# Ordering the DRAM row buffers x1 and x3 by image, x, y in a two-layer metaformer kernel

## The chip, the cores and the metric

The kernel runs on one core of a Trainium2 chip. The metric is the device time of one execution in microseconds. The median of three runs of the kernel before is 9597.13 us (9574.89 to 9607.36).

## The reference

The input is x, f32 of shape 16 images, 128 channels, 128 by 128 positions. Two layers follow one another. Below, y is the slow position (rows of the image) and x the fast one, and a token is one position with its 128 channels.

```python
# layer 0
x = x + L0_conv(ln_c(x))                 # random-feature linear attention over the 16384 tokens of an image
t = tokens(x); t = t + L0_ffn(ln_t(t))   # t[b, y*128 + x, c]
# layer 1
x = x + L1_conv(ln_c(x))                 # dwconv(sign(x), w) + dwconv(x, sign(w)), 3x3, depthwise
t = tokens(x); t = t + L1_ffn(ln_t(t))
# ffn: each of 64 experts picks the 8 tokens of an image with the highest probability (softmax over tokens)
vals, idx = top_k(softmax(t @ gate_w.T + gate_b, over tokens), 8)
pooled = sum(t[idx] * vals);  out = gelu([pooled, 1] @ w1) ... @ w2
outputs[idx] += out * vals               # scatter-add into the picked tokens
```

The output has the layout of the input (image, channel, y, x).

## The kernel before

Two buffers in DRAM hold the state between the layers as rows of 128 f32 (512 B), one row a token: `scratch.x1` after the attention of layer 0 and `scratch.x3` after the convolution of layer 1. In both the row number is image * 16384 + y * 128 + x. Behind the 16 images each has spare rows, to which a scatter sends tokens that another pick has already written.

The kernel runs these parts in order, with a barrier between them:

- `keys` reads the input by 1 MB pieces (128 channels of 8 KB) and accumulates the attention context.
- `queries` reads the input again, makes the attention output and adds it. A step handles four y of an image (512 tokens). The result `qa_x1` has x on the partitions and four y beside one another. SyncE stores it to x1 (`image_rows`, line 740; the DMA at line 814), 512 DMAs of 256 KB. Eight buffers are in turn, and ScalarE waits for `stored` before it reuses one. The gate's scores of layer 0 are collected on the way and their eight best per quarter kept in `k.best` and `k.best_at`.
- `experts` (layer 0) merges the candidates in one VectorE chain (lines 1087 to 1140), works out each pick's row number in f32 (`cand_f`, `tok`), packs it by a DMA of SyncE, which waits for `step` 9, gathers the rows with GpSimd (line 1149, indirect, 64 DMAs of 128 rows), runs the expert networks, and scatters the sums back (line 1343).
- `convolve` works image by image with x on the partitions. `cv_x` holds two images. ScalarE issues the load of an image from x1 (line 1777) and the store of the one before to x3 (line 1769), each in 16 pieces (`pair`) of eight y, 512 KB a DMA, both by `image_of` (line 1615). An image is convolved in 32 chunks of four channels. For each chunk GpSimd normalises (lines 1932, 1934), ScalarE and VectorE split into f16 parts and signs (1731, 1732, 1870), TensorE multiplies by band matrices (1682), VectorE adds into `cv_x` (1816). SyncE loads the bands, 594 KB for two channels, from DRAM into four buffers (line 1650), 64 loads for each image. The statistics, powers, scaling and gate scores of the image before and the statistics of the next one are woven into the same loop, most of them in its first 25 chunks.
- `experts` (layer 1) does the same on x3.
- `to_channels` turns x3 into the layout of the output, 512 groups of four y (512 tokens). SyncE loads a group of 256 KB into one of eight buffers (line 2030), TensorE transposes four times (2043), VectorE and ScalarE take turns to copy (2056), and GpSimd stores 128 channels of 2 KB to `out` (line 2072). SyncE waits for `turned` before it loads a buffer again.

Before, the group load takes tokens as they lie, with p running over x:

```python
source = rows[0:nb * S, :].rearrange("(i r t p) d -> i r p t d", r=R, t=4, p=128)
```

Of the kernel before, what the change touches and what calls it, by code (L numbers as in the profile page):

```python
# [10 lines left out]
ALU = mybir.AluOpType  # L11
AX = mybir.AxisListType

NB, C, H, W = 16, 128, 128, 128
S = H * W
# [480 lines left out]
QUADS = 16  # L496
# [242 lines left out]

def image_rows(dram, nb):  # L740

    return dram[0:nb * S, :].rearrange("(b j q y x) d -> b j q x y d", b=nb, j=2, q=QUADS, y=4)


def queries(nc, sem, p, k, nb, scratch):
# [264 lines left out]
def experts(nc, sem, p, k, nb, layer, rows):  # L1010
# [4 lines left out]
    with ExitStack() as scope:  # L1015
        def sb(name, shape, dt=F32):
            return scope.enter_context(nc.sbuf_tensor(tag + name, shape, dt))

        cand = sb("cand", [64, nb, 64])
        cand_u = sb("cand_u", [64, nb, 64], U32)  # L1020
        cand_f = sb("cand_f", [64, nb, 64])
        half_top = sb("half_top", [64, 2, nb])
        group_u = sb("group_u", [64, nb, 64], U32)
        group_f = sb("group_f", [64, nb, 64])
        PICK = 3 + 2 * 64
        sums = sb("sums", [64, 2, nb])
        top = sb("top", [64, nb, 8])
        pos = sb("pos", [64, nb, 8], U32)
# [23 lines left out]
        loaded, step, es, packed, gathered, gstat, gdev, pooled = (  # L1052
            sem(tag + n) for n in ("loaded", "step", "es", "packed", "gathered", "gstat", "gdev", "pooled"))
# [7 lines left out]
        with nc.Block() as block:  # L1061
            @block.sync
            def _(sp):
                for hf in range(2):
                    part = slice(64 * hf, 64 * hf + 64)
                    sp.dma_start(cand[:, :, 32 * hf:32 * hf + 32], k.best[part, :, :]).then_inc(loaded, 16)
                    sp.dma_start(cand_u[:, :, 32 * hf:32 * hf + 32], k.best_at[part, :, :]).then_inc(loaded, 16)
                    sp.dma_start(sums[:, hf, :], k.total[part, :]).then_inc(loaded, 16)
                sp.dma_start(b1[:, :], p.weight1[layer][:, C, :]).then_inc(loaded, 16)
                sp.wait_ge(step, 9)  # L1070
                for hf in range(2):
                    part = slice(64 * hf, 64 * hf + 64)
                    sp.dma_start(at_f[part, :], tok2[:, hf, :, :].rearrange("p b q -> p (b q)")).then_inc(packed, 16)
                    sp.dma_start(wt[part, :], prob2[:, hf, :, :].rearrange("p b q -> p (b q)")).then_inc(packed, 16)
                sp.wait_ge(packed, 64)

            @block.scalar
            def _(act):
                act.wait_ge(step, 3)
                nc.scalar.activation(d2[:, :, :], d2[:, :, :], ACT.Exp)  # L1080
                nc.scalar.activation(prob[:, :, :], prob[:, :, :], ACT.Exp).then_inc(es, 1)

            @block.vector
            def _(dve):
                v = nc.vector
                dve.wait_ge(loaded, 16 * 7)
                for b in range(nb):
                    v.max(top[:, b, :], cand[:, b, :])

                v.tensor_scalar(group_u[:, :, :], cand_u[:, :, :], 0xFFFFFE00, None, ALU.bitwise_and).then_inc(gstat, 1)  # L1090
                dve.wait_ge(gstat, 1)
                v.tensor_copy(group_f[:, :, :], group_u[:, :, :])
                v.tensor_copy(cand_f[:, :, :], cand_u[:, :, :]).then_inc(gstat, 1)
                dve.wait_ge(gstat, 2)
                v.tensor_tensor(cand_f[:, :, :], cand_f[:, :, :], group_f[:, :, :], ALU.add).then_inc(step, 1)
                dve.wait_ge(step, 1)
                for hf in range(2):
                    last = v.tensor_reduce(half_top[:, hf, :], cand[:, :, 32 * hf:32 * hf + 32], AX.X, ALU.max)
                last.then_inc(gstat, 1)
                dve.wait_ge(gstat, 3)  # L1100
                for hf in range(2):
                    v.tensor_tensor(d2[:, hf, :], half_top[:, hf, :], top[:, :, 0], ALU.subtract)
                v.tensor_tensor(prob[:, :, :], top[:, :, :], top[:, :, 0:1].broadcast_to([64, nb, 8]), ALU.subtract)

                for n in range(8):
                    last = v.tensor_scalar(cand_f[:, :, 8 * n:8 * n + 8], cand_f[:, :, 8 * n:8 * n + 8],
                                           4096.0 * (n % 4) + 512.0 * (n // 4), None, ALU.add)
                last.then_inc(step, 1)
                dve.wait_ge(step, 2)
                for b in range(nb):  # L1110
                    v.max_index(pos[:, b, :], top[:, b, :], cand[:, b, :])
                    v.tensor_scalar(cand_f[:, b, :], cand_f[:, b, :], float(b * S), None, ALU.add)
                v.memset(tok[:, :, :], 0.0).then_inc(step, 1)
                dve.wait_ge(step, 3)
                v.tensor_copy(posf[:, :, :], pos[:, :, :]).then_inc(step, 1)
                dve.wait_ge(step, 4)
                pick = PICK - 2 * 64
                for q in range(64):
                    v.scalar_tensor_tensor(hit[:, :, :], posf[:, :, :], float(q), cand_f[:, :, q:q + 1].broadcast_to([64, nb, 8]),
                                           ALU.is_equal, ALU.mult).then_inc(gstat, 1)  # L1120
                    pick += 1
                    dve.wait_ge(gstat, pick)
                    v.tensor_tensor(tok[:, :, :], tok[:, :, :], hit[:, :, :], ALU.add).then_inc(gstat, 1)
                    pick += 1
                    dve.wait_ge(gstat, pick)
                dve.wait_ge(es, 1)
                v.tensor_tensor(tot[:, :, :], sums[:, :, :], d2[:, :, :], ALU.mult).then_inc(step, 1)
                dve.wait_ge(step, 5)
                v.tensor_tensor(d2[:, 0, :], tot[:, 0, :], tot[:, 1, :], ALU.add).then_inc(step, 1)
                dve.wait_ge(step, 6)  # L1130
                v.reciprocal(d2[:, 1, :], d2[:, 0, :]).then_inc(step, 1)
                dve.wait_ge(step, 7)
                v.tensor_tensor(prob[:, :, :], prob[:, :, :], d2[:, 1, :].rearrange("p (b a) -> p b a", a=1)
                                .broadcast_to([64, nb, 8]), ALU.mult).then_inc(step, 1)
                dve.wait_ge(step, 8)
                for hf in range(2):
                    for src, dst in ((tok, tok2), (prob, prob2)):
                        last = v.tensor_copy(dst[:, hf, :, :], src[:, :, :].rearrange("p b (q h) -> p h b q", h=2)[:, hf, :, :])
                last.then_inc(step, 1)
                v.tensor_tensor(sel[:, :], k.ident[:, 0:64], k.ident[:, 64:128], ALU.add)  # L1140
                v.memset(half[:, :], -0.5)
                dve.wait_ge(packed, 64)
                v.tensor_copy(at_u[:, :], at_f[:, :])

        with nc.Block() as block:
            @block.gpsimd
            def _(pool):
# [5 lines left out]
                gp = nc.gpsimd  # L1153
                pool.wait_ge(gstat, PICK + 1)
                gp.tensor_tensor(w[:, 0, :], bn[:, :, 1], bn[:, :, 4], ALU.subtract)
# [33 lines left out]
            def _(pe):  # L1189
                for b in range(nb):  # L1190
                    pe.wait_ge(gstat, PICK + 1 + 4 * b + 4)
                    for q in range(4):
# [8 lines left out]
        R = 4  # L1201
# [341 lines left out]
PAIRS = 16  # L1543
# [15 lines left out]
def convolve(nc, sem, p, k, nb, scratch):  # L1559

    with ExitStack() as scope:
# [51 lines left out]
        ready = sem("cv_ready")  # L1613

        def image_of(dram):
            return dram[0:nb * S, :].rearrange("(b p y x) d -> b p x y d", b=nb, p=PAIRS, y=8)
        source, sink = image_of(scratch.x1), image_of(scratch.x3)

        def blocks(eng, body):
# [377 lines left out]
def to_channels(nc, sem, k, nb, rows, out):  # L1997

    GROUPS = nb * S // 512
    R = 8  # L2000
    with ExitStack() as scope:
        def sb(name, shape, dt=F32):
            return scope.enter_context(nc.sbuf_tensor(name, shape, dt))
        x = sb("tc_x", [128, R, 4, 128])
# [3 lines left out]
        stored = [sem(f"tc_stored{n}") for n in range(R)]  # L2008
        turned = Flow(sem("tc_turned"), R)
        moved = [Flow(sem(f"tc_moved{n}"), R // 2) for n in range(2)]  # L2010
        source = rows[0:nb * S, :].rearrange("(i r t p) d -> i r p t d", r=R, t=4, p=128)
        sink = out.rearrange("b c h w -> b c (h w)").rearrange("b c (j r t) -> b j r c t", j=S // 512 // R, r=R)
        J = S // 512 // R
        steps = GROUPS // R
# [8 lines left out]
        with nc.Block() as block:  # L2023
            @block.sync
            def _(sp):
                def body(i, r, first):
                    if not first:
                        until(sp, turned, i, r + 1 - R)
                        settle(sp)
                    sp.dma_start(x[:, r, :, :], source[bass.ds(i, 1), r, :, :, :].rearrange("a p t d -> (a p) t d")) \  # L2030
                        .then_inc(x_in[r], 16)
                loop(sp, body)

# [165 lines left out]
```

## Time and profile before

| | |
|---|---|
| median of three runs | 9597.13 us (9574.89 to 9607.36) |
| the profiled execution | 9586.86 us |
| its span, first to last instruction | 9585.2 us |
| TensorE, VectorE, ScalarE, GpSimd busy | 80%, 77%, 53%, 68% |
| DMA moved | 1701.79 MB in 1694696 packets, of which 1341040 under 2 KB |
| mean granted TensorE clock | 0.879 |

The stages of that execution, as spans of time: `keys` until about 1970 us, `queries` from 2035 to 4677, `experts` of layer 0 until 5290, `convolve` until 8239, `experts` of layer 1 until 8844, `to_channels` until the end.

Busy shares are means over these stages, so they have to be read stage by stage. The DMA share is the mean busy share of 16 DMA engines; packets of an engine can overlap, so it passes 1.00. SPq, ACTq and POOLq are the sequencers of SyncE, ScalarE and GpSimd, on which DMAs are issued. A DMA instruction lasts until its descriptors are handed over, and longer when its queue is full.

### The profile page before, as it was taken

The numbers are of one execution on the slowest core, as the hardware profiler recorded it, in microseconds if no ns is written. First come the engines' busy times: TensorE is split into PE (matmuls) and PEld (weight loads), VectorE is DVE, ScalarE is ACT, GpSimd is POOL, SyncE is SP. The second block draws the span as 40 slices with busy tenths as digits, with TensorE's granted clock in tenths as the row PEclk, the third lists the DMA queues.
The fourth block names the chain that finished last, engine by engine and source line by source line (L and its number), as shares of the span: only waits on it lengthen the run. The fifth ranks groups of instructions, "written<-read, shape, count | busy, mean of one in ns | idle before, by whom it ended". The sixth has DMA issues, their size and how long they took to land. (4 is left out here: it accounts for less than half of the span.)

```text
span 9585.2 us, 227054 instructions
## 1 busy us (share of the span) xinstructions
PE 7653.3 (80%) x63295; PEld 6827.8 (71%) x63295; DVE 7425.4 (77%) x22912; ACT 5108.7 (53%) x14354; POOL 6511.8 (68%) x8672
## 2 busy tenths in 40 slices
PE   4999999989899999999377487787787788286766
PEld 4888888888888888888356466666666667165544
DVE  4999999989898998989526698898899898426222
ACT  2666666678888888888300255455455455200221
POOL 2777777767777777777412798898898888403333
PEclk9999999999999999999656899999999999656555
DMA  5222222223333333333132899999999999232999
GB/s 213 75 75 74 72 75 75 71 82 106 100 105 99 105 105 100 105 99 105 40 101 71 279 321 301 316 322 299 317 323 300 317 321 293 56 114 82 370 368 352
DMA packets 1694696, 1701.79 MB, mean 178 GB/s; under 512 B 224240, under 2 KB 1341040, under 8 KB 1656688
## 3 DMA queue, kind: packets, MB, share of 16 engines
q1 hardware_dynamic: 1103472, 1232.71, 40.0%
q10 hardware_dynamic: 541184, 308.59, 10.7%
q0 software_dynamic: 49152, 151.04, 4.1%
q8 instruction: 266, 4.36, 0.2%
q14 instruction: 622, 5.10, 0.2%
HBM read 1238.83 MB, written 452.04 MB: 176 GB/s over the span
## 5 line engine op out<-in xcount | busy, mean ns | idle before, releaser
L1682 PE MATMUL ps_conv<-cv_parts,cv_band 128*128 128x127 f16 (+1 forms) x12288 | 1517.9, 227 | 288.1 <-DMA cv_band<-bands 158.1
L1682 PE MATMUL ps_conv<-cv_signs,cv_band 128*128 128x127 f16 (+1 forms) x12288 | 1514.4, 227 | 2.0 <-issue 2.0
L1682 PEld LDWEIGHTS ps_conv<-cv_parts,cv_band 128*128 128x128 bf16 x12288 | 1006.7, 102 | 481.2 <-issue 225.1
L1682 PEld LDWEIGHTS ps_conv<-cv_signs,cv_band 128*128 128x128 f16 x12288 | 998.2, 102 | 2.4 <-issue 2.3
L845 PE MATMUL ps_queries<-ctx,qa_qt 128*128 (+1 forms) x4096 | 835.1, 349 | 190.9 <-ACT qa_qt L900 113.6
L1731 ACT ACTIVATE cv_parts<-cv_norm 128x512 f16<-128x512 f32 x512 | 322.7, 630 | 1238.1 <-POOL cv_norm L1934 1169.7
L1816 DVE SCALAR_TENSOR_TENSOR cv_x<-ps_conv,unscale,cv_x 128x128 f32<-128x128 f32 x2048 | 835.8, 477 | 158.4 <-PE ps_conv L1682 145.8
L845 PEld LDWEIGHTS ps_queries<-ctx,qa_qt 128*128 128x128 f32 x4096 | 683.0, 196 | 296.1 <-issue 137.2
L1932 POOL TENSOR_TENSOR cv_norm<-cv_x,cv_mean 128x512 f32<-128x512 f32 x512 | 789.8, 1543 | 95.9 <-DVE cv_parts L1870 82.8
L886 ACT ACTIVATE qa_qp<-qa_qb,qa_bias,qa_sc 128x128 f32<-128x128 f32 x2048 | 841.9, 490 | 9.7 <-POOL qa_bias L980 9.7
L248 PE MATMUL ps_keys<-wk,ka_x 128*128 128x192 f32 x4096 | 842.5, 329 | 0.0
L309 ACT ACTIVATE ka_kp<-ka_kb,ka_bias,ka_sc 128x128 f32<-128x128 f32 x2048 | 841.3, 484 | 0.0
L951 DVE SCALAR_TENSOR_TENSOR qa_qb<-ps_queries,qa_rs,bq 128x192 f32<-128x192 f32 x2048 | 710.0, 409 | 75.9 <-PE ps_queries L835 68.8
L835 PE MATMUL ps_queries<-wq,qa_x 128*128 128x192 f32 x4096 | 756.6, 328 | 8.1 <-DMA qa_x<-in_x 5.4
L344 DVE SCALAR_TENSOR_TENSOR ka_kb<-ps_keys,ka_rs,bk 128x192 f32<-128x192 f32 x2048 | 745.4, 409 | 9.7 <-PE ps_keys L248 5.2
L1934 POOL TENSOR_TENSOR cv_norm<-cv_norm,cv_rs 128x512 f32<-128x512 f32 x512 | 719.4, 1405 | 40.2
L259 PE MATMUL ps_keys<-ka_kp,ka_xt 128*128 128x129 f32 x4096 | 645.2, 281 | 103.5 <-ACT ka_kp L309 103.3
L936 DVE SCALAR_TENSOR_TENSOR qa_x<-ps_queries,qa_dinv,qa_x 128x192 f32<-128x192 f32 x2048 | 704.3, 406 | 0.1
L2043 PE MATMUL ps_tc<-ident,tc_x 128*128 128x128 f32 x2048 | 516.0, 414 | 226.6 <-DMA tc_x<-x_rows 222.5
L259 PEld LDWEIGHTS ps_keys<-ka_kp,ka_xt 128*128 128x128 f32 x4096 | 576.4, 192 | 139.2 <-issue 76.4
L835 PEld LDWEIGHTS ps_queries<-wq,qa_x 128*128 128x128 f32 x4096 | 659.2, 192 | 10.9 <-DMA qa_x<-in_x 5.7
L895 ACT COPY qa_x<-ps_queries 128x384 f32<-128x384 f32 x1024 | 439.1, 480 | 392.1 <-PE ps_queries L860 272.4
(286 smaller groups left out, 21430.0 us busy)
## 6 DMA issues: line engine op xcount, KB each, us to landing
cv_band<-bands SPq DMA_DIRECT2D x1024, 594.0 KB, 6.1
ka_x<-in_x SPq DMA_DIRECT2D x128, 1024.0 KB, 4.8
qa_x<-in_x SPq DMA_DIRECT2D x128, 1024.0 KB, 5.1
x_rows<-qa_x SPq DMA_DIRECT2D x512, 256.0 KB, 2.3
cv_x<-x_rows ACTq DMA_DIRECT2D x256, 512.0 KB, 7.8
x_rows<-cv_x ACTq DMA_DIRECT2D x256, 512.0 KB, 9.7
tc_x<-x_rows SPq DMA_DIRECT2D x512, 256.0 KB, 8.2
out<-tc_o POOLq DMA_DIRECT2D x512, 256.0 KB, 5.7
```

Source lines behind the costliest of these rows:

```text
L248: last = nc.tensor.matmul(ps[:, u % 4, 192 * e:192 * e + 192], x[:, s, 128 * t:128 * t + 128], k.wk[:, :], start=True, stop=True)
L259: last = nc.tensor.matmul(ps[:, 6 + s % 2, 0:129], xt[:, s, t, 0:128], kp[:, s % 2, t, :], start=t == 0, stop=t == T - 1)
L309: last = nc.scalar.activation(kp[:, s % 2, t, 0:128], kb[:, s, t, 64:192], ACT.Exp, bias=bias[:, s, t:t + 1], scale=sc[:, s, t:t + 1])
L344: last = v.scalar_tensor_tensor(kb[:, s, t, :], ps[:, u % 4, 192 * e:192 * e + 192], rs[:, s, t:t + 1], k.bk[:, :], ALU.mult, ALU.add)
L835: last = nc.tensor.matmul(ps[:, e, 192 * a:192 * a + 192], x[:, c, 128 * tt:128 * tt + 128], k.wq[:, :], start=True, stop=True)
L845: last = nc.tensor.matmul(ps[:, 4 + e, 193 * a:193 * a + 193], qt[:, s2 % 2, 128 * t:128 * t + 128], k.ctx[:, bass.ds(i2 // 2, 1), :].rear ...
L886: last = nc.scalar.activation(qp[:, s2 % 2, t, :], qb[:, s2 % 8, t, 64:192], ACT.Exp, bias=bias[:, h, tt:tt + 1], scale=sc[:, h, tt:tt + 1])
L951: last = nc.vector.scalar_tensor_tensor(qb[:, s % 8, t, :], ps[:, e, 192 * a:192 * a + 192], rs[:, tt:tt + 1], k.bq[:, :], ALU.mult, ALU.add)
L1682: last = nc.tensor.matmul(out[:, to], weights.bitcast(BF16) if kind == 0 else weights, moving, start=dy == 1 and step == 0, stop=dy == 2 a ...
L1816: last = v.scalar_tensor_tensor(X[:, q, :, c], ps[:, u % 4, 128 * n:128 * n + 128], k.unscale[:, c:c + 1], X[:, q, :, c], ALU.mult, ALU.add)
L1932: gp.tensor_tensor(norm[:, u % 2, :, :], x, by_row[0], ALU.subtract).then_inc(made.sem, 1)
L1934: gp.tensor_tensor(norm[:, u % 2, :, :], norm[:, u % 2, :, :], by_row[1], ALU.mult).then_inc(made.sem, 1)
```

## The change

The rows of x1 and x3 are ordered image, x, y: the row number becomes image * 16384 + x * 128 + y. In `queries` and `to_channels` a partition's four y are then one piece of 2 KB, in `convolve` its eight y one of 4 KB, in place of pieces of 512 B 64 KB apart; the pieces of neighbouring partitions lie 64 KB apart. The tiles in the core's memory and the number of DMAs stay as they are. In `experts` the row number of a candidate is put together from three bit fields of its place: seven bits of x times 128, two bits of y, three more bits of y times 8, and the parts of y that follow from the quarter and half. The gather and scatter take the same rows at other addresses. `PICK`, a count of semaphore steps, grows by the six added ones.

```diff
 def image_rows(dram, nb):
-    return dram[0:nb * S, :].rearrange("(b j q y x) d -> b j q x y d", b=nb, j=2, q=QUADS, y=4)
+    return dram[0:nb * S, :].rearrange("(b x j q y) d -> b j q x y d", b=nb, j=2, q=QUADS, y=4)
...
-        PICK = 3 + 2 * 64
+        PICK = 9 + 2 * 64
...
-                v.tensor_scalar(group_u[:, :, :], cand_u[:, :, :], 0xFFFFFE00, None, ALU.bitwise_and).then_inc(gstat, 1)
-                dve.wait_ge(gstat, 1)
-                v.tensor_copy(group_f[:, :, :], group_u[:, :, :])
-                v.tensor_copy(cand_f[:, :, :], cand_u[:, :, :]).then_inc(gstat, 1)
-                dve.wait_ge(gstat, 2)
-                v.tensor_tensor(cand_f[:, :, :], cand_f[:, :, :], group_f[:, :, :], ALU.add).then_inc(step, 1)
-                dve.wait_ge(step, 1)
+                for n, (mask, factor) in enumerate(((0x7F, 128.0), (0x180, 1.0 / 128), (0xE00, 1.0 / 64))):
+                    v.tensor_scalar(group_u[:, :, :], cand_u[:, :, :], mask, None, ALU.bitwise_and).then_inc(gstat, 1)
+                    dve.wait_ge(gstat, 3 * n + 1)
+                    v.tensor_copy(group_f[:, :, :], group_u[:, :, :]).then_inc(gstat, 1)
+                    dve.wait_ge(gstat, 3 * n + 2)
+                    if n:
+                        last = v.scalar_tensor_tensor(cand_f[:, :, :], group_f[:, :, :], factor, cand_f[:, :, :], ALU.mult, ALU.add)
+                    else:
+                        last = v.tensor_scalar(cand_f[:, :, :], group_f[:, :, :], factor, None, ALU.mult)
+                    last.then_inc(gstat if n < 2 else step, 1)
+                    dve.wait_ge(gstat, 3 * n + 3) if n < 2 else dve.wait_ge(step, 1)
...
-                dve.wait_ge(gstat, 3)
+                dve.wait_ge(gstat, 9)
...
-                                           4096.0 * (n % 4) + 512.0 * (n // 4), None, ALU.add)
+                                           32.0 * (n % 4) + 4.0 * (n // 4), None, ALU.add)
...
         def image_of(dram):
-            return dram[0:nb * S, :].rearrange("(b p y x) d -> b p x y d", b=nb, p=PAIRS, y=8)
+            return dram[0:nb * S, :].rearrange("(b x p y) d -> b p x y d", b=nb, p=PAIRS, y=8)
...
-        source = rows[0:nb * S, :].rearrange("(i r t p) d -> i r p t d", r=R, t=4, p=128)
+        source = rows[0:nb * S, :].rearrange("(b x j r t) d -> b j r x t d", b=nb, x=W, r=R, t=4)
...
-                    sp.dma_start(x[:, r, :, :], source[bass.ds(i, 1), r, :, :, :].rearrange("a p t d -> (a p) t d")) \
+                    sp.dma_start(x[:, r, :, :], source[bass.ds(i // J, 1), bass.ds(i % J, 1), r, :, :, :]
+                                 .rearrange("b j x t d -> (b j x) t d")) \
                         .then_inc(x_in[r], 16)
```

## Rows read from the trace of the kernel before

**Rows 1.** Windows of 200 us; columns as in the second line (PE is TensorE).

```profile
core 0: us, PE busy (x) PEld busy (x) DVE busy (x) ACT busy (x) POOL busy (x), PEclk, DMA share, GB/s
1000.00:1200.00 200.00, 184.12 (x1383) 177.54 (x1382) 193.64 (x645) 136.82 (x322) 152.70 (x141) 1.00 0.26 73
...
3000.00:3200.00 200.00, 188.21 (x1376) 178.74 (x1375) 186.36 (x552) 172.37 (x628) 158.18 (x404) 0.98 0.34 108
...
6600.00:6800.00 200.00, 162.22 (x1981) 136.31 (x1979) 183.63 (x577) 101.16 (x214) 178.26 (x104) 0.95 0.95 319
...
9000.00:9200.00 200.00, 140.19 (x566) 98.53 (x564) 49.10 (x71) 40.99 (x71) 76.05 (x141) 0.58 1.08 368
```

**Rows 2.** The page's DMA issues by line: count, KB each, median us to landing.

```profile
cv_band<-bands SPq DMA_DIRECT2D x1024, 594.0 KB, 6.1
...
x_rows<-qa_x SPq DMA_DIRECT2D x512, 256.0 KB, 2.3
cv_x<-x_rows ACTq DMA_DIRECT2D x256, 512.0 KB, 7.8
x_rows<-cv_x ACTq DMA_DIRECT2D x256, 512.0 KB, 9.7
tc_x<-x_rows SPq DMA_DIRECT2D x512, 256.0 KB, 8.2
out<-tc_o POOLq DMA_DIRECT2D x512, 256.0 KB, 5.7
```

**Rows 3.** Windows of 1 us in `keys`, the middle of one load of x.

```profile
1015.00:1016.00 1.00, 1.00 (x9) 0.86 (x7) 0.81 (x5) 0.64 (x3) 0.46 (x1) 1.00 0.99 418
```

**Rows 4.** Windows of 5 us in the steady convolution.

```profile
6045.00:6050.00 5.00, 3.85 (x62) 3.69 (x59) 4.10 (x10) 2.11 (x4) 4.95 (x3) 1.00 1.10 372
...
6085.00:6090.00 5.00, 3.94 (x43) 2.72 (x40) 5.00 (x16) 0.02 (x1) 5.00 (x2) 1.00 1.10 367
...
6180.00:6185.00 5.00, 4.70 (x81) 4.30 (x78) 4.99 (x9) 0.00 (x0) 5.00 (x2) 1.00 0.99 341
...
6195.00:6200.00 5.00, 3.44 (x56) 2.94 (x53) 3.93 (x10) 1.55 (x3) 4.92 (x4) 1.00 0.94 339
...
6225.00:6230.00 5.00, 3.85 (x62) 3.69 (x60) 4.07 (x9) 2.11 (x4) 4.97 (x3) 1.00 1.09 381
```

**Rows 5.** Windows of 2 us: image 0's load, first x3 loads, x3 loads beside stores.

```profile
5310.00:5312.00 2.00, 0.00 (x0) 0.00 (x0) 2.00 (x12) 0.00 (x0) 2.00 (x1) 0.50 1.21 290
8846.00:8848.00 2.00, 1.25 (x6) 1.08 (x7) 0.10 (x1) 0.00 (x0) 0.00 (x0) 0.50 1.01 285
8858.00:8860.00 2.00, 0.65 (x3) 0.66 (x4) 0.00 (x0) 0.50 (x1) 1.04 (x2) 0.50 1.06 393
```

**Rows 6.** Line 2030: duration ns min/median/max of an issue, first and last start.

```profile
L2030 SPq DMA_DIRECT2D tc_x<-x_rows x512: 372/1072/2722, 8843.9 to 9564.4; - x171
```

**Rows 7.** Timeline of the last stage: start us, us, engine, line.

```profile
8849.46 5.15 PE L2043 MATMUL ps_tc<-ident,tc_x 128*128 128x128 f32 x24 [0.71 <-DMA tc_x<-x_rows]
...
8854.49 0.54 POOL L2072 DMA_DIRECT2D out<-tc_o  x1 [0.26 <-issue]
```

**Rows 8.** Waits of 8850 to 9585 us: us in total, times, longest.

```profile
DVE tc_o L2056 <- PE ps_tc L2043: 548.4, 255, 4.8
...
PE ps_tc L2043 <- DMA tc_x<-x_rows: 206.3, 351, 2.7
```

**Rows 9.** Waits of 5700 to 7800 us, the steady convolution.

```profile
PE ps_conv L1682 <- DMA cv_band<-bands: 95.6, 117, 3.1
...
ACT cv_parts L1731 <- issue: 26.7, 12, 3.9
```

**Rows 10.** Line 1769, the store of an image: columns as in rows 6.

```profile
L1769 ACTq DMA_DIRECT2D x_rows<-cv_x x256: 378/468/4775, 5488.5 to 8208.0; - x128
```

**Rows 11.** Timeline of the convolution's start, VectorE.

```profile
5298.19 1.64 DVE L1846 BATCH_NORM_STATS2 cv_bn<-cv_x 128x6 f32<-128x128 f32 x8 [8.40 <-DMA cv_x<-x_rows]
5302.91 1.65 DVE L1846 BATCH_NORM_STATS2 cv_bn<-cv_x 128x6 f32<-128x128 f32 x8 [3.08 <-DMA cv_x<-x_rows]
```

**Rows 12.** Timeline of the picks' arithmetic in layer 0, VectorE.

```profile
4687.56 0.67 DVE L1090 TENSOR_SCALAR e_group_u<-e_cand_u 64x1024 uint32<-64x1024 uint32 x1
4688.26 0.69 DVE L1092 CAST e_group_f<-e_group_u 64x1024 f32<-64x1024 uint32 x1
...
4689.59 1.22 DVE L1095 TENSOR_TENSOR e_cand_f<-e_cand_f,e_group_f 64x1024 f32<-64x1024 f32 x1
```

**Rows 13.** Waits of SyncE from 4650 to 5300 us.

```profile
SPq L1073 <- DVE e_prob L1138: 57.7, 1, 57.7
```

## The prediction

> **What bounds the kernel now.** I began with the busy time by stretches of 200 us, because the kernel is four stages with different limits [rows 1]. In the first row (x is loaded and projected) and the second (queries, where x1 is stored) VectorE and TensorE are busy over 180 of 200 us and the DMA engines a quarter to a third: no transfer sets the pace. In the third (the convolution, 5290 to 8240 us) VectorE, GpSimd and DMA are all near 0.9, so this view doesn't say which one decides. In the last (the turn of x3 into channels, 8844 to 9585 us) no engine is above 141 of 200 us while DMA is at 1.08.
>
> The issues by line come next [rows 2]. Four lines move a buffer of rows, 134 MB each; the pieces are 512 B, since y of one x lies 64 KB from the next y. The other big transfers have longer pieces: 594 KB bands of 2376 B pieces, `out` of 2 KB pieces at a pitch of 64 KB.
>
> Then I looked for moments at which one kind of transfer has the DMA engines alone [rows 3 to 5]. The x load (8 KB pieces at a pitch of 64 KB) moves 418 GB/s at a share of 0.99. The load of image 0 of x1 (512 B pieces) moves 290 GB/s at 1.21, and the first loads of x3 move 285. Bands alone give 341 [rows 4]. A mixture of x3 loads and `out` stores gives up to 393 [rows 5]. So a 512 B piece takes 16 x 512 B / 290 GB/s = 28 ns of one engine, an 8 KB piece 16 x 8192 / 418 = 314 ns. The straight line through both is 9 ns + 0.0372 ns per byte, which makes a 2 KB piece 85 ns (385 GB/s) and a 4 KB piece 161 ns (406 GB/s). That line is an estimate; no row shows aligned pieces of 2 or 4 KB alone.
>
> The last stage is bound by DMA. SyncE's 512 issues start at 8843.9 and 9564.4, which is 720.5/511 = 1.410 us a group, with a median issue of 1.07 us and a shortest of 0.37 us: the queue pushes back [rows 6]. TensorE waits for these loads 206 us, and VectorE, one of the two that copy, waits 548 us for TensorE [rows 8]. TensorE itself did six groups in 5.15 us, 0.86 us each at the 1.2 GHz level, when data was there [rows 7]. So it is not next until 0.86 us, and GpSimd, at 0.54 us an issue [rows 7], isn't either.
>
> The convolution is bound by VectorE and GpSimd in turn. At 6085 to 6090 us both are busy 5.00 of 5 us with DMA at 1.10; at 6195 to 6200, with no x traffic left, GpSimd is at 4.92 [rows 4]. A DMA share near one is here mostly backlog that nobody awaits. In 2100 us of the steady state (11.7 images of 180 us; the same pattern returns 180 us later [rows 4]) the direct waits on transfers are 95.6 us of TensorE for bands and 26.7 us of ScalarE whose issue blocked its queue [rows 9]. TensorE is not full, and much of that is hidden.
>
> **Turn into channels.** Before, a group's load costs an engine 32 x 28 = 0.90 us and its `out` 262144 B at 418 GB/s = 0.63 us, together 1.53 us, while the group takes 1.41: the mixture overlaps by 1.085. After, the load is 8 x 85 = 0.68 us, together 1.31, and by the same overlap 1.21 us. I take 1.25 us (419 GB/s), because no row of this trace exceeds the 418 of rows 3. The bounds are 1.21 us and, if the mixture can't pass 393 GB/s, 1.334 us. That saves (1.410 - 1.25) x 512 = **82 us**, bounds 39 and 102. Dividing i by J for the address is some register work on SyncE, which has 0.88 us between its 0.37 us and the new period to hide it. If that cover were gone the period would grow by what exceeds it.
>
> **Convolution.** 16 images x 2 x 8.4 MB in 4 KB instead of 512 B pieces: an engine's share is 2048 x 28 = 57 us an image before and 256 x 161 = 41 us after, of about 171 (0.95 x 180). The 16 us are beside other work. What can reach the path is the sum of the direct waits, 122 us in 2100, over some 2800 us of stage 163 us; the floor is nothing. I take 1 us an image, 15 us: most band waits come where bands alone fill the engines, which the change leaves as it is, and where ScalarE blocks (an issue lasts up to 4.78 us, median 0.47 [rows 10]) GpSimd is mostly in one of its 3 to 5 us powers, which hides it. At the start VectorE waits 8.40 us for the first piece of image 0 and 3.08 for the second [rows 11], then is bound by its own statistics (1.65 us a piece); faster loads give back perhaps 5 us (bounds 0 and 8). Together **20 us**, bounds 0 and 171. What is late next are VectorE and GpSimd, as now. ScalarE issues as many DMAs as before.
>
> **Queries.** Storing x1 is the same 512 issues by SyncE of 256 KB. The stretch has DMA at 0.34, and reuse of a buffer comes eight slots later. Nothing on the path, either way; if that cover were gone, an issue would cost the engines 0.68 in place of 0.90 us.
>
> **Row numbers of picks.** In both expert stages VectorE works alone in a chain that the gather awaits (SyncE waits 57.7 us a layer for its end [rows 13]). Removed [rows 12]: one mask 0.67, two casts 0.69 each, one add 1.22 us, 3.3 in sum. Added: three masks and three casts, 3 x 1.36 = 4.1; one multiplication by a constant, unseen at this shape in f32, between the mask's 0.67 and the add's 1.22, taken as the mask's because both have one operand; two fused multiply-adds at 1.22 (two operands, as the add). Sum 7.2, and six more semaphore waits of some 0.05 us: +4.2 us a layer, **+8.5 us**, bounds 7 and 10. Queued behind these waits is only the rest of that chain. The gather and the scatter take 512 B rows as before: 0.
>
> **Sum.** -82 - 20 + 8.5 = -94 us. On the profiled execution (span 9585.2, run 9586.9) that is 9493; the median of the runs shown is 10.3 us higher, so 9503 against 9597.
>
> **Rivals.** *B, the convolution gives more.* If half of the direct waits are on the path, 82 us there instead of 15: 9436. For it: DMA is over 1.0 for 100 of 180 us. Against: VectorE is full in just those windows. *C, the ceiling of the mixture.* If loads and stores together can't pass 393 GB/s, the last stage gives 39 us, and with nothing from the convolution the time is 9567. For it: rates of 370 to 393 are all that the mixed stage shows. *D, slower: bands starve.* If an engine takes pieces of the two queues in turn, a band piece of 2376 B (110 ns at 341 GB/s) now waits for 28 ns of x and afterwards for 161 ns. A store and a load of one pair (16 pieces an engine) then hold bands back 2.6 us in a burst, 256 bursts. If half of each is exposed, 256 x 1.3 = +333 us, with the rest of the sum 9856. It decides when a band lands later than the four buffers reach ahead, three units or some 9 us in the stretch with x traffic; today the median landing is 6.1 us [rows 2], and the total of x time shrinks, so I give it little. *E, slower: the pitch.* All 128 pieces of a DMA now begin 64 KB apart, where before they filled four or eight solid blocks of 64 KB. If they crowd on part of the memory and the loads alone fall a fifth below 290 GB/s, the last stage loses (0.90/0.8 - 0.90) x 512 = 116 us: 9721. It decides at 290 GB/s. Against it stand the 418 GB/s of the x load, which has that pitch with longer pieces. The Trainium skill (DMA: Bandwidth & Descriptors, Latency and other measured facts) warns of this mechanism: a row pitch at large powers of two was seen to cut 207 GB/s at 512 KiB to 164 at 2 MiB and 103 at 4 MiB. By the trend of these figures 64 KB would be harmless, and the trace agrees for 8 KB pieces [rows 3]. *F, the length of a piece changes nothing.* Then only the added arithmetic is left: 9606. The same page (Specifications) has such a rule, at least 512 B for line rate. By that rule the 512 B pieces should already run at the pace of 8 KB ones; the trace doesn't agree, 290 against 418 GB/s [rows 3, 5].
>
> **Chances.** The forecast 0.60, B 0.18, C 0.10, D 0.04, E 0.04, F 0.04. A measurement of this kernel can tell about 0.3%, 29 us, from no change. The forecast and B are faster, C (at that border) and F the same, D and E slower: 0.78, 0.14, 0.08. The range reaches from B with some room for the upper bound of the last stage, 9400, to C, 9570; D, E and F stay outside.
>
> **What would show it.** In the trace of the changed kernel: SyncE's issues of `tc_x` 1.25 us apart and nearer 0.37 us long, the stage near 410 to 420 GB/s (C: 393; E: under 370); image 0 of x1 loading at 400 GB/s alone instead of 290 (F: 290); the DMA share in the steady convolution at 0.86, an image still 179 us (B: 175; D: over 185, with long waits of TensorE for `cv_band`); the chain after the first maxima of an expert stage 4 us longer. I am wrong if the last stage keeps 1.41 us a group, or if the convolution moves by more than 3 us an image.

## The result and the profile after

The median of the kernel after is 9537.27 us (9527.34 to 9547.43, four runs) against 9594.29 us of the kernel before (9574.89 to 9607.36, four runs). The ratio is 0.9942, 95% interval 0.9930 to 0.9953, so the change makes the kernel 0.6% faster, 57 us at the medians. The forecast was 94 us faster, 9503 us.

The profiled execution took 9537.82 us (span 9536.2), 49.0 us less than the one before. First the 200 us windows, in the same stretches as [rows 1], then the DMA issues by line, as [rows 2], and the page's chain that ended last.

```profile
core 0: us, PE busy (x) PEld busy (x) DVE busy (x) ACT busy (x) POOL busy (x), PEclk, DMA share, GB/s
1000.00:1200.00 200.00, 184.11 (x1384) 177.77 (x1384) 193.70 (x642) 137.23 (x322) 153.53 (x140) 1.00 0.26 73
3000.00:3200.00 200.00, 188.05 (x1370) 178.49 (x1369) 186.41 (x556) 173.22 (x633) 158.38 (x405) 0.98 0.34 106
6600.00:6800.00 200.00, 163.55 (x1981) 136.53 (x1982) 182.67 (x567) 103.09 (x218) 180.43 (x106) 0.96 0.92 324
9000.00:9200.00 200.00, 141.59 (x614) 98.23 (x614) 52.81 (x77) 45.15 (x77) 82.87 (x153) 0.65 1.03 401
```

```profile
cv_band<-bands SPq DMA_DIRECT2D x1024, 594.0 KB, 6.0
...
x_rows<-qa_x SPq DMA_DIRECT2D x512, 256.0 KB, 2.3
cv_x<-x_rows ACTq DMA_DIRECT2D x256, 512.0 KB, 6.3
x_rows<-cv_x ACTq DMA_DIRECT2D x256, 512.0 KB, 6.8
tc_x<-x_rows SPq DMA_DIRECT2D x512, 256.0 KB, 9.0
out<-tc_o POOLq DMA_DIRECT2D x512, 256.0 KB, 6.2
```

```profile
DMA tc_x<-x_rows 6%; PE ps_tc L2048 1%; SPq L2034 0%; SPq L474 0%; SPq L2023 0%; ACT tc_o L2061 0%; POOL out L2077 0%; SPq L493 0%; POOLq L2077 0%; POOLq L2023 0%; POOLq L474 0%
```

The chain of the kernel before ran mostly over SyncE's issues, 1.07 us each in the median [rows 6]:

```profile
SPq L2030 4%; DMA tc_x<-x_rows 2%; PE ps_tc L2043 0%; SPq L493 0%; SPq L474 0%; SPq L2019 0%; POOL out L2072 0%; DVE tc_o L2056 0%; POOLq L2072 0%; POOLq L2019 0%; POOLq L474 0%
```

Only the last window has changed in kind: 401 GB/s in place of 368 at a lower DMA share. The convolution's landings are shorter (6.3 and 6.8 us in place of 7.8 and 9.7), yet VectorE and GpSimd are as busy there as before. The program now ends in the time of the loads themselves.

To see where the 49 us went I split both executions at five issues: the first store of x1, the first read of the candidates in `experts`, the first load of x1 in `convolve`, the same of layer 1, and the first load of `tc_x`. These are stages in us:

| stage | before | after | difference |
|---|---|---|---|
| to the first store of x1 | 2034.5 | 2032.0 | -2.5 |
| queries | 2643.6 | 2652.9 | +9.3 |
| experts, layer 0 | 612.3 | 617.6 | +5.3 |
| convolution | 2948.6 | 2944.7 | -3.9 |
| experts, layer 1 | 605.0 | 608.8 | +3.8 |
| last stage | 741.3 | 680.3 | -61.0 |

The last stage gives more than everything. The next rows are those of its loads, line 2034 in the kernel after, and then the waits of 8860 to 9536 us. The queue no longer pushes SyncE back: the median issue is 0.33 us in place of 1.07 [rows 6]. TensorE still waits for loads 303 times, 0.6 us each. First and last issue are 657.8 us apart, 1.287 us a group in place of 1.410.

```profile
L2034 SPq DMA_DIRECT2D tc_x<-x_rows x512: 332/333/1407, 8855.9 to 9513.7; - x171
```

```profile
ACT tc_o L2061 <- PE ps_tc L2048: 662.3, 246, 167.4
DVE tc_o L2061 <- PE ps_tc L2048: 487.6, 246, 17.7
PE ps_tc L2048 <- DMA tc_x<-x_rows: 190.8, 303, 1.4
```

In the convolution two waits changed places. From 5700 to 7800 us ScalarE's blocked issues (26.7 us before [rows 9]) are gone, while TensorE's waits for bands rose from 95.6 us to this:

```profile
PE ps_conv L1686 <- DMA cv_band<-bands: 119.4, 131, 4.1
```

The two sums, 122 and 119 us, are nearly equal. That is chance: the experiments below show that each wait has its own cause, and a second profile of the kernel before has 34 us of blocked issues.

The pick arithmetic of layer 0 is in VectorE's timeline. The chain up to the next operation lasts 4701.94 - 4694.41 = 7.53 us. Before it was 3.28 us, from 4687.56 [rows 12] to 4690.84, where the same TENSOR_REDUCE starts.

```profile
4694.41 0.67 DVE L1091 TENSOR_SCALAR e_group_u<-e_cand_u 64x1024 uint32<-64x1024 uint32 x1
4695.11 0.69 DVE L1093 CAST e_group_f<-e_group_u 64x1024 f32<-64x1024 uint32 x1
4695.83 0.68 DVE L1098 TENSOR_SCALAR e_cand_f<-e_group_f 64x1024 f32<-64x1024 f32 x1
...
4697.99 1.22 DVE L1096 SCALAR_TENSOR_TENSOR e_cand_f<-e_group_f,e_cand_f 64x1024 f32<-64x1024 f32 x1
...
4701.94 0.68 DVE L1102 TENSOR_REDUCE e_half_top<-e_cand 64x16 f32<-64x512 f32 x1
```

### The profile page after: what moved, and what is told of

Read it like the earlier page. It is cut to its first block and busy times, and to the rows that moved or that the text cites. A ratio compares the mean times of both kernels' runs of the same rounds, so it can differ in the third digit from the quotient of the medians.

```text
span 9536.2 us, 227064 instructions
## 1 busy us (share of the span) xinstructions
PE 7608.3 (80%) x63295; PEld 6796.0 (71%) x63295; DVE 7432.4 (78%) x22922; ACT 5111.4 (54%) x14354; POOL 6520.8 (68%) x8672
## 5 line engine op out<-in xcount | busy, mean ns | idle before, releaser
L248 PEld LDWEIGHTS ps_keys<-wk,ka_x 128*128 128x128 f32 x4096 | 643.9, 191 | 0.2
```

The lines of the kernel that those rows point to most:

```text
L248: last = nc.tensor.matmul(ps[:, u % 4, 192 * e:192 * e + 192], x[:, s, 128 * t:128 * t + 128], k.wk[:, :], start=True, stop=True)
```

## Experiments

**Theory.** The gain is the load of x3 in the last stage, bound by DMA, where an engine's time per piece sets the pace. The convolution is bound by VectorE and GpSimd and gives a few us at its start. **Rivals.** In the last stage, the depth of the buffers or a ceiling in GB/s; in the convolution, waits for bands on the path; in the queries, a real cost of the strided stores; and the pitch of 64 KB.

### One buffer at a time

```diff
-        source, sink = image_of(scratch.x1), image_of(scratch.x3)
+        source, sink = image_of(scratch.x1, "(b x p y)"), image_of(scratch.x3, "(b p y x)")   # only x1
+        source, sink = image_of(scratch.x1, "(b p y x)"), image_of(scratch.x3, "(b x p y)")   # only x3
```

Of the two added lines each kernel has one; `image_of` takes the order as a second argument. The picks' arithmetic and the DMAs of `queries` and `to_channels` follow, each layer in its own order.

> Only x1 is in the new order (its store by the queries, its load by the convolution, the picks of layer 0); x3 stays as before. Theory 1, the gain is the load of x3 in the last stage: that stage stays at 741 us, the convolution between 2940 and 2950 us, the time at 9594 + 4 for the picks of layer 0 and -5 to 0 in the convolution, 9590 to 9600 us. Rival, half of the convolution's 4 us and perhaps the +9.3 us of the queries belong to x1: if the strided stores of x1 really cost the queries 9 us, the query stage (from the first store of x1 to its end) is again near 2652 us here and the time near 9603; if that was spread from run to run, it is near 2643 us.

> Only x3 is in the new order (its store by the convolution, its load in the last stage, the picks of layer 1); x1 stays as before. Theory 1, the gain is the load of x3 in the last stage: that stage takes 680 us, the time is 9594 - 61 + 4 = 9537 us, with a few us either way for the convolution, whose first loads are the slow ones again (290 GB/s, VectorE waits 8 us for the first piece). If the strided stores of x1 cost the queries 9 us, the query stage is near 2643 us here and the time near 9530; if that was spread, the stage can be at either value. If each half gave part of the last stage's gain (no mechanism that I see), the stage would be at 700 us or more.

> The changed kernel once more, for the spread of its stages. If the +9.3 us of the query stage are a cost of the new stores, it takes 2652 us again; if they are spread, it lies between 2640 and 2650 in this run or the others. The last stage: 680 us within 3.

> The kernel before once more, for the spread of its stages. The convolution (from the first load of x1 to the first expert instruction behind it) took 2948.6 us in its first profile, against 2944.7, 2946.0, 2945.9, 2944.0, 2938.8, 2944.0 and 2946.8 in seven profiles with both new orders, 2942.5 with x1's alone and 2956.0 with x3's alone. If the new orders give the convolution anything, it lies at 2945 or above here; TensorE's waits for bands in 2100 us of it 95 us again (110 to 126 in all eight with x3's new order, 94.9 with x1's alone), if the 4 KB stores of x3 hold the bands back. If that was spread, they can be at 110 or more here.

> Only x3 in the new order, once more, for one number: the convolution, from its first load of x1 to the first expert instruction behind it. If x3's 4 KB stores cost the convolution some 7 us (2956.0 us in the first profile against 2948.6 and 2948.3 of the kernel before), it takes 2953 to 2959 us again; if that was spread, 2944 to 2951. TensorE's waits for bands 110 to 126 us in 2100 either way.

Measured: x1 alone 9576.85 us, ratio 0.9999 (0.9989 to 1.0008); x3 alone 9526.11 us, ratio 0.9943 (0.9926 to 0.9959), both against 9579.63. So the whole gain is x3's. The kernel before took 9594.29 us in the first set of runs and 9579.63 in this one, so the differences are to be compared: -3 us for x1 and -54 for x3, where -4 to +6 and -57 were expected. The single repeats took 9589.90 us (before), 9526.73 (after) and 9529.83 (x3 alone). The stages, from the profile of each:

| kernel | queries | experts 0 | convolution | experts 1 | last stage | bands' waits in 2100 us |
|---|---|---|---|---|---|---|
| before, twice | 2643.6, 2649.1 | 612.3, 612.3 | 2948.6, 2948.3 | 605.0, 604.9 | 741.3, 742.2 | 95.6, 96.3 |
| x1 alone | 2633.6 | 617.6 | 2942.5 | 603.5 | 741.4 | 96.0 |
| x3 alone, twice | 2638.8, 2645.5 | 611.5, 614.0 | 2956.0, 2949.2 | 607.9, 607.7 | 680.2, 680.0 | 121.1, 111.7 |
| after, twice | 2652.9, 2638.8 | 617.6, 617.3 | 2944.7, 2946.0 | 608.8, 608.0 | 680.3, 679.6 | 119.4, 115.4 |

The bands' waits are read from 5700 to 7800 us, in the second profile of after from 5701 to 7801; some that the expectations name are from stretches a few us apart. The last stage's 61 us belong to x3's load and hold within 1 us. The picks cost 5 us in layer 0 and 3 to 4 in layer 1, each only where that layer's order is new. The query stage is anywhere between 2634 and 2653 us, with 2633.6 and 2638.8 in the new order, so its +9.3 was spread. The 7 us that x3 alone seemed to cost the convolution did not return in the second profile (2949.2), so it was spread too. The waits for bands are no spread: with x3's new order they are 112 to 121 us, without it 95.6 to 96.3, and x1's order doesn't move them. So it is x3's stores in the new order, not x1's loads, that hold the bands back. ScalarE's blocked issues are another matter: 26.7 and 33.8 us in the two profiles of before, 8.9 and 7.2 with x3 alone, 1.9 with x1 alone, none after. With x1 alone they nearly vanish and the waits for bands stay at 96.0 us, so the one did not turn into the other. The same waits, x1 alone and then x3 alone:

```profile
PE ps_conv L1697 <- DMA cv_band<-bands: 96.0, 116, 2.9
...
ACT cv_parts L1746 <- issue: 1.9, 1, 1.9
```

```profile
PE ps_conv L1697 <- DMA cv_band<-bands: 121.1, 126, 3.6
...
ACT cv_parts L1746 <- issue: 8.9, 9, 1.8
```

### Pieces and pitch by themselves

```diff
+for store in (False, True):
+    for kind in kinds:                      # 32 DMAs of 512 KB each, ring of 16 buffers
+        ...
+        (sp.dma_start(side, mine) if store else sp.dma_start(mine, side)).then_inc(done[r], 16)
```

> The changed kernel with a block behind it in which SyncE alone moves rows between x3 or x1 and a ring of 16 buffers, 32 DMAs of 512 KB of each kind, nothing else running: first seven kinds of loads, then the same seven of stores. Kinds: 4 KB, 2 KB, 1 KB and 512 B pieces at a pitch of 64 KB, 4 KB pieces without a pitch (one solid 512 KB), 4 KB pieces at a pitch of 68 KB, and 512 B pieces in the arrangement of before. By my line of 9 ns + 0.0372 ns per byte: 406, 385, 348, 292 GB/s, then 406, 406, 292, so 41, 44, 48, 57, 41, 41 and 57 us per kind of 16.8 MB. Rival, the pitch of 64 KB costs something: the solid kind and the one of 68 KB are faster than the first, 410 to 418 against under 400 GB/s. Rival, the piece's length doesn't matter from 512 B on: all seven at one rate. If stores follow another line than loads (their pieces wait for the write), the seven stores are slower than the loads of the same kind. The probe adds some 14 x 48 = 670 us to the time.

Measured, windows of the steady middle of each kind. Loads, in the order of the expectation (4 KB, 2 KB, 1 KB, 512 B, solid, pitch of 68 KB, old arrangement):

```profile
9550.00:9574.00 24.00, 0.00 (x0) 0.00 (x0) 0.00 (x0) 0.00 (x0) 0.00 (x0) 0.50 1.03 410
9586.00:9616.00 30.00, 0.00 (x0) 0.00 (x0) 0.00 (x0) 0.00 (x0) 0.00 (x0) 0.50 1.05 387
9642.00:9670.00 28.00, 0.00 (x0) 0.00 (x0) 0.00 (x0) 0.00 (x0) 0.00 (x0) 0.50 1.10 348
9686.00:9730.00 44.00, 0.00 (x0) 0.00 (x0) 0.00 (x0) 0.00 (x0) 0.00 (x0) 0.50 1.21 290
9750.00:9774.00 24.00, 0.00 (x0) 0.00 (x0) 0.00 (x0) 0.00 (x0) 0.00 (x0) 0.50 1.03 410
9790.00:9816.00 26.00, 0.00 (x0) 0.00 (x0) 0.00 (x0) 0.00 (x0) 0.00 (x0) 0.50 1.03 410
9830.00:9878.00 48.00, 0.00 (x0) 0.00 (x0) 0.00 (x0) 0.00 (x0) 0.00 (x0) 0.50 1.21 290
```

And the stores, of which three stand here (4 KB, 2 KB, 512 B); the solid kind and the one of 68 KB gave 405 and 406, 1 KB gave 343, the old arrangement 283.

```profile
9890.00:9920.00 30.00, 0.00 (x0) 0.00 (x0) 0.00 (x0) 0.00 (x0) 0.00 (x0) 0.50 1.02 406
9934.00:9968.00 34.00, 0.00 (x0) 0.00 (x0) 0.00 (x0) 0.00 (x0) 0.00 (x0) 0.50 1.03 382
...
10030.00:10080.00 50.00, 0.00 (x0) 0.00 (x0) 0.00 (x0) 0.00 (x0) 0.00 (x0) 0.50 1.03 286
```

The last two columns are the DMA share and GB/s. The line drawn through 512 B and 8 KB said 406, 385, 348 and 292 GB/s; loads gave 410, 387, 348 and 290. The pitch makes no difference: 410 with 64 KB, with 68 KB and without one, and 290 in either arrangement of 512 B pieces. Both rivals fall. Stores of a kind are 1 to 2% slower than its loads. This kernel took 10232.02 us, with the probe behind its last stage.

### What bounds the last stage now

```diff
-    R = 8
+    R, L, OL = 8, 2, 1       # t1; t2: 16, 1, 1; t3: 16, 2, 1; t4: 16, 2, 2
-        x = sb("tc_x", [128, R, 4, 128])
+        x = sb("tc_x", [128, R // L, 4 * L, 128])
```

L groups come with one load, OL groups leave with one store, and R groups have a place in the load buffers and as many in those of `out`.

> The changed kernel with the last stage's loads in pieces of 4 KB: one DMA of 512 KB brings two groups, 4 such buffers in place of 8 of 256 KB, the same 2 MB in SBUF. Theory 1, the engines' time per piece sets the period: alone, a group's 2 KB loads cost 256 KiB / 387 GB/s = 0.677 us, its out stores 0.684 us (383 GB/s), together 1.361 us, of which 1.287 is measured, an overlap of 1.058; with 4 KB loads (410 GB/s) 0.639 + 0.684 = 1.323, /1.058 = 1.251 us, 18 us less in the stage (662 us). Rival, a ceiling near 410 GB/s whatever the pieces: 1.28 us, 0 to 4 us less. Rival, the depth decides: buffers come free later, in halves of 512 KB, so the period grows, stage over 690 us.

> The changed kernel with 16 buffers for loads and for out in the last stage in place of 8, pieces of 2 KB as before. Theory 1, the DMA engines are full (share 1.04) and more in the queue gives nothing: period 1.28 to 1.29 us, stage 677 to 681 us. Rival, the depth decides (a load lands 9.0 us after its issue and 8 buffers last 8 x 1.287 = 10.3 us, TensorE waits for loads 302 times): with 16 the waits of TensorE all but vanish and the period goes to 1.25 us or less, stage 640 to 665 us.

> The changed kernel with both: 4 KB pieces for the loads and 4 MB of load buffers (8 of 512 KB), 16 for out. Theory 1 (time per piece): 1.251 us a group, stage 662 us, no less than with 4 KB pieces at the old depth. Ceiling near 410 GB/s: 1.28 us, 676 to 680 us. If the depth decides, this is better than 4 KB at the old depth by 15 us or more.

> As the run before, and out too is stored in pieces of 4 KB (one DMA of 512 KB for two groups). Theory 1 (time per piece): 0.639 + 0.645 (406 GB/s) = 1.284 us, /1.058 = 1.214 us a group, 432 GB/s, stage 643 us, time near 9500 us. Ceiling near 410 GB/s: 1.28 us a group and 676 to 680 us; then the change has taken nearly all that there is in this stage, and the forecast's 419 GB/s is out of reach for any pieces.

| kernel | median us | ratio to before | last stage |
|---|---|---|---|
| t1, 4 KB loads, same depth | 9516.76 | 0.9919 (0.9902 to 0.9936) | 667.4 |
| t2, 2 KB, 16 buffers | 9536.47 | 0.9937 (0.9920 to 0.9954) | 674.4 |
| t3, 4 KB loads, deep | 9516.57 | 0.9916 (0.9899 to 0.9932) | 659.5 |
| t4, 4 KB both, deep | 9515.28 | 0.9913 (0.9896 to 0.9929) | 657.2 |

The same window in t1, t2, t3 and t4:

```profile
9000.00:9200.00 200.00, 153.67 (x630) 101.29 (x629) 54.08 (x79) 46.23 (x79) 85.36 (x159) 0.62 1.02 411
```

```profile
9000.00:9200.00 200.00, 132.14 (x609) 92.82 (x608) 52.57 (x76) 44.56 (x76) 83.30 (x155) 0.70 1.04 406
```

```profile
9000.00:9200.00 200.00, 161.49 (x612) 107.43 (x612) 52.58 (x76) 44.17 (x76) 81.59 (x152) 0.53 1.03 419
```

```profile
9000.00:9200.00 200.00, 138.39 (x632) 111.70 (x632) 54.52 (x79) 46.24 (x79) 41.97 (x79) 0.64 1.03 420
```

Doubling the depth alone gave 6 us of stage with 2 KB loads and 8 us with 4 KB loads, and the medians of t1 and t3 are equal (9516.76 and 9516.57). With 2 KB loads TensorE's waits for loads stayed (202 us from 8860 to 9510). So the depth gives little, and the expectation that it decides falls. Longer loads gave 13 us at the old depth and 15 when deep, longer stores another 2. A ceiling at 410 GB/s falls as well. But theory 1 had said 18 us for t1 and 37 for t4, where 13 and 23 were measured, and 6 to 8 of the 23 are the depth's. Neither was right in size. Dividing the sum of the prices alone by the period measured shows why. A period is 524288 B by the rate of the window, prices alone are 262144 B by the probe's rates:

| loads, stores | alone, us | rate | period, us | alone / period |
|---|---|---|---|---|
| 512 B, 2 KB (before) | 0.904 + 0.686 = 1.590 | 368 | 1.425 | 1.12 |
| 2 KB, 2 KB (after) | 0.677 + 0.686 = 1.363 | 401 | 1.307 | 1.04 |
| 2 KB, 2 KB, deep (t2) | 1.363 | 406 | 1.291 | 1.06 |
| 4 KB, 2 KB (t1) | 0.639 + 0.686 = 1.325 | 411 | 1.276 | 1.04 |
| 4 KB, 2 KB, deep (t3) | 1.325 | 419 | 1.251 | 1.06 |
| 4 KB, 4 KB, deep (t4) | 0.639 + 0.646 = 1.285 | 420 | 1.248 | 1.03 |

The period here is 1 to 2% above the one from the first to the last issue, as the first buffers are filled at once. The mixture overlaps 12% with 512 B loads and 3 to 6% with any longer pieces. Between 2 and 4 KB loads it doesn't change at either depth. No window of 100 us or more in any run passed 420 GB/s, and t3 and t4 lie at 419 and 420 there: a ceiling near 420 is not excluded by these runs.

The runs with 4 KB loads and 2 KB stores show something else. The wait has moved from the loads to the stores of `out`: ScalarE and VectorE, which copy, now wait for a buffer of `out` to come free. From 8860 to 9510 us in t1:

```profile
ACT tc_o L2064 <- DMA out<-tc_o: 484.3, 246, 2.2
DVE tc_o L2064 <- DMA out<-tc_o: 457.1, 246, 2.3
```

In the kernel after these waits are 19.6 and 17.1 us. The median landing of `out` rose from 6.2 to 8.8 us, and that of the loads fell from 9.0 to 6.9 us though each brings twice as much. With 4 KB on both sides (t4) the copies no longer wait for `out`, and TensorE's wait for loads is back at 214 us (39 in t1). So here too the queue with the longer pieces holds the other one back, and here it is the loads that do it.

### Is the convolution sensitive to DMA at all

```diff
-                    sp.dma_start(band[:, unit % 4, :, :], k.bands[2 * unit:2 * unit + 2, 0:128 * TAPS * BAND]
+                    sp.dma_start(band[:, unit % 4, 0:1, :], k.bands[2 * unit:2 * unit + 1, 0:128 * TAPS * BAND]
```

> The changed kernel in which each band DMA brings only the first of its two channels, half of the bytes; the other channel's band stays zero, so half of the convolution's result is left out. The work of the engines is the same, 304 MB of 608 MB of DMA traffic go. Theory: the convolution is bound by VectorE and GpSimd in turn, the bands' waits (some 119 us of TensorE in 2100) are mostly hidden: it takes 2915 to 2945 us, though the waits for bands are below 20 us and the DMA share is near 0.5. Rival: the waits are on the path; then half of 119/2100 x 2940 = 167 us and more goes, 2780 to 2860 us.

> The same edit on the kernel before: half of the bands' bytes, 512 B pieces for x1 and x3. Theory: what the order of the rows gives the convolution is the start of image 0 and some blocked issues, less some waits for bands; with the engines half empty only the start is left: 3 to 8 us slower than the same edit on the changed kernel. If 512 B pieces cost the convolution more than that, it shows here without the bands' share: over 10 us.

Half of the convolution's result is left out. Zeroing the band buffers takes VectorE some 5 us ahead of the first load, which lengthens the stage `experts` of layer 0 and not the convolution (622.6 us in place of 617.6, and 617.7 in place of 612.3 with the old order).

Measured: 9509.82 us on the changed kernel (ratio 0.9923, 0.9906 to 0.9940), the convolution 2930.8 us; on the kernel before one run of 9556.4 us, the convolution 2925.0. The waits for bands and the window, on the changed kernel:

```profile
PE ps_conv L1687 <- DMA cv_band<-bands: 9.3, 11, 2.1
```

```profile
5700.00:7800.00 2100.00, 1701.14 (x20280) 1459.01 (x20278) 1896.97 (x5750) 1049.43 (x2174) 1866.86 (x1077) 0.91 0.67 204
```

The share fell to 0.67 and not to the 0.5 that I had written, since x's traffic and the other halves stay. On the changed kernel TensorE's waits fell from 119 to 9 us in 2100, which is 154 us over the stage (110 x 2945 / 2100), and the stage gave 14 of them (8 to 16 against the spread of its whole-band profiles). On the kernel before, the waits for bands fell from 95.6 to 9.0 us and the blocked issues from 26.7 to 0.2, 159 us over the stage, and it gave 24 (2948.6 to 2925.0). So about one in ten of these waits is on the path, by the old order's single profile one in seven. The rival with 2780 to 2860 us falls. With half of the bands, the old order was 6 us faster instead of 3 to 8 us slower; single profiles of one kernel differ by as much (2956.0 and 2949.2), so this comparison settles nothing beyond that the order of the rows is worth little there.

## Why the prediction was right, and where it was not

**Direction, chances and bounds.** Faster, as forecast; the measured terms lie within their bounds (61 in 39 to 102, 4 in 0 to 171, and 8.5 in 7 to 10), and the time lies in its range. The size was too large: 94 us forecast, 57 measured at the medians. Between the profiles it is 49, which has the +9.3 us of the queries and the -2.5 ahead of them in it. That -61, -4 and +9 add up to nearly the 57 of the medians is partly luck, since profiles of one kernel differ by 10 us and more.

**Turn into channels: -82 forecast, -61.0 measured.** The mechanism held: the load of x3 alone carried it (e2), the piece lengths have the prices of the line (387 for 385 GB/s), and TensorE still waits for loads, so no engine came next. The address costs SyncE nothing that shows, as an issue is 0.33 us and the pace 1.287. The step that failed is "by the same overlap 1.21 us", and with it the 1.25 us that I took in its place: the overlap of 1.085 was carried from 512 B loads to 2 KB loads. I had also priced `out`, which has 2 KB pieces, at the 418 GB/s of 8 KB ones; its own price is 382 GB/s, which makes the overlap before 1.12. Carried to 2 KB loads, 1.363 / 1.12 is 1.22 us, so this error changed nothing. With pieces of 2 KB on both sides the mixture overlaps only 4% in the window, 6% by the issues (1.363 / 1.287), and 1.287 us came out between issues. 0.037 us by 512 is 19 of the 21 us missed. The cap of 418 GB/s was no bad bound, since 420 is what the longest pieces reach; the error was to take it for the value with pieces of 2 KB. Rival C, a ceiling of 393 for the mixture, was wrong, as 401 to 403 and with longer pieces 420 were reached; but the measured 61 us lie midway between its 39 and my 82.

**Convolution: -20 forecast, -4 measured.** Of this, 5 us at the start were right: VectorE waits 6.41 and 0.38 us for the first two pieces in place of 8.40 and 3.08 [rows 11], and image 0 loads at 409 to 412 GB/s.

```profile
5308.24 1.64 DVE L1850 BATCH_NORM_STATS2 cv_bn<-cv_x 128x6 f32<-128x128 f32 x8 [6.41 <-DMA cv_x<-x_rows]
5310.26 1.64 DVE L1850 BATCH_NORM_STATS2 cv_bn<-cv_x 128x6 f32<-128x128 f32 x8 [0.38 <-DMA cv_x<-x_rows]
```

```profile
5308.00:5310.00 2.00, 0.00 (x0) 0.00 (x0) 1.64 (x8) 0.00 (x0) 0.00 (x0) 0.50 1.03 411
5310.00:5312.00 2.00, 0.00 (x0) 0.00 (x0) 1.64 (x8) 0.00 (x0) 0.00 (x0) 0.50 1.02 412
```

Over all profiles with whole bands, the four with x1's old order lie at 2948.3 to 2956.0 us and the eight with the new one between 2938.8 and 2946.8; their means are 6 us apart. The step that failed is "I take 1 us an image, 15 us". It was close to nothing. Only about a tenth of the direct waits is on the path, and they hardly shrank: the blocked issues went, but bands waited 16 to 25 us longer in 2100 where x3 is stored in its new order. In kind that is rival D, at a hundredth of its price: I had written +333 us, and 20 us more of waits are 28 over the stage, of which a tenth is about 3 us. I had given it a chance and no term. D expected it from loads and stores alike, and only the stores show it here; that the engines take pieces in turn was not shown. B needed 82 us from half of the direct waits; taking nearly all of them away gave 14 and 24 us, so B fell.

**Queries: 0 forecast.** Nothing that would show in the spread of 2634 to 2653 us.

**Row numbers of picks: +8.5 forecast.** The chain is 4.25 us longer a layer, 8.5 in sum, and the stages 5 and 3 to 4 us. The unseen multiplication by a constant took 0.68 us, with 0.67 for it in the sum.

**E and F.** The pitch costs nothing (410 GB/s with and without), and the length of a piece changes much (290 to 410). Of the Trainium skill's two rules (DMA: Bandwidth & Descriptors), the one on the row pitch (Latency and other measured facts) is in line with that: its figures begin to fall at 512 KiB and more, and 64 KB is harmless here. The other (Specifications), at least 512 B for line rate, doesn't agree: 512 B pieces reach 290 of 410 GB/s in either arrangement.

The tests that the prediction named: the issues are 1.287 us apart instead of 1.25, the stage at 401 instead of 410 to 420; image 0 at 411 (forecast 400); the steady convolution's DMA share 0.90 instead of 0.86; the picks' chain 4 us longer, as forecast. Neither sign of being wrong came: the last stage did not keep 1.41 us a group, and the convolution moved by 0.2 to 0.4 us an image.

## What to carry to other kernels

Price each kind of transfer by its own piece length, `out` included, and don't carry a measured overlap of one mixture to another: here it fell from 12% with 512 B loads to 3 to 6% with longer ones. In the last stage, 512 B to 2 KB gave 61 us, 2 KB to 4 KB on both sides another 17, and twice the depth 6 to 8. Where the engines and not the DMA set the pace, shorter transfers give only what stands at the start. And look for where a wait went: longer pieces of one queue can keep another's waiting, as the 4 KB loads did with the stores of `out`.

## What of the hardware was not expected

- A transfer's rate follows 9.4 ns + 0.0367 ns per byte for a piece and engine closely: drawn again through the probe's 290 and 410 GB/s it gives 387 and 348 GB/s for 2 and 1 KB, as measured.
- Loads and stores have nearly the same rate, but not the same share: at 512 B loads show 1.21 and stores 1.03. A share above 1 is so no measure of how full the engines are; both kinds hold a steady rate there with 16 buffers in turn.
- 420 GB/s was the most in a long window, whatever the pieces and the depth. The Trainium skill (DMA: Bandwidth & Descriptors, Where 436 GB/s comes from) has 435 GB/s for the ports into SBUF; the runs come to 97% of it, and don't show whether that is what bounds them.
- Long pieces in one queue can hold another queue's transfers back, and not in every case. x3's stores in 4 KB pieces raised the waits for bands from 96.0 to 119.4 us, x1's loads in 4 KB pieces left them at 96.0. In the last stage 4 KB loads raised the landing of the 2 KB stores from 6.2 to 8.8 us. What makes the difference was not tried, nor whether the stores act by the length of the piece or by the order of the addresses, which changed together.
